# Removing spare products and normalising an attention layer's result by quarters in the tail of its loop, on one Trainium2 core

**Profile.** The page is one execution under the profiler, slowest core; times in us unless marked ns, Lnnn a source line. Parts: engine busy times, 40 slices in busy tenths (PEclk is TensorE's granted clock), DMA queues, the critical chain, the costliest instruction groups (busy, mean ns, idle before and its releaser), DMA issues.

```text
span 248.9 us, 6657 instructions
## 1 busy us (share of the span) xinstructions
PE 229.2 (92%) x2836; PEld 124.8 (50%) x2836; DVE 138.8 (56%) x247; ACT 130.5 (52%) x218; POOL 92.8 (37%) x107
## 2 busy tenths in 40 slices
PE   8989999899999979999999998899989978899994
PEld 4557545584344435655664443465667523455230
DVE  0442665436865767688313274688672075834882
ACT  2857687476364576466327465756464362312330
POOL 6000007441301339666610003776684000554861
PEclk9999999999999999999999999999999999999999
DMA  6508202323051000000000100000000006740002
GB/s 228 170 5 265 103 0 84 91 87 84 1 179 24 0 0 5 0 4 3 5 1 0 34 0 3 0 4 3 3 3 3 3 0 172 193 82 3 0 0 84
DMA packets 7035, 12.01 MB, mean 48 GB/s; under 512 B 2080, under 2 KB 4000, under 8 KB 6848
## 3 DMA queue, kind: packets, MB, share of 16 engines
q1 hardware_dynamic: 6240, 10.90, 14.3%
q10 hardware_dynamic: 576, 0.70, 0.9%
q0 software_dynamic: 192, 0.00, 0.0%
HBM read 8.82 MB, written 2.79 MB: 47 GB/s over the span
## 4 chain that ended last, share of the span: by engine, by line
PE 74%; DVE 9%; ACT 7%; issue 4%; POOL 3%; DMA 2%; ACTq 0%; DVEq 0%; POOLq 0%
PE psum L919 7%; PE psum L1118 7%; PE psum L1168 6%; PE psum L1085 6%; PE psum L927 5%; PE psum L938 4%; PE psum L1112 4%; PE psum L1257 4%; PE psum L1275 4%; PE psum L1255 3%; PE psum L1191 3%; PE psum L1002 3%; PE psum L983 3%; ACT soft L644 2%; DMA gate<-tm_rows 2%
## 5 line engine op out<-in xcount | busy, mean ns | idle before, releaser
L478 POOL TENSOR_TENSOR soft<-soft,rinv 128x512 f32<-128x512 f32 x32 | 33.3, 1042 | 24.7 <-DVE rinv L858 24.6
L644 ACT ACTIVATE soft<-psum 128x512 f32<-128x512 f32 x32 | 19.1, 598 | 29.4 <-PE psum L1168 29.4
L845 DVE TENSOR_REDUCE mx<-psum 128x8 fp32r<-128x512 f32 x32 | 21.6, 680 | 15.6 <-PE psum L1118 15.6
L919 PE MATMUL psum<-cst 128*128 128x256 f32 x96 | 24.5, 390 | 0.0
L1168 PE MATMUL psum<-cst,soft 128*128 128x128 f32 x128 | 20.8, 286 | 3.0 <-POOL soft L478 1.4
L855 DVE TENSOR_REDUCE rsum<-soft 128x8 f32<-128x512 f32 x32 | 21.5, 673 | 2.8 <-ACT soft L638 2.8
L638 ACT ACTIVATE soft<-psum 128x512 f32<-128x512 f32 x32 | 19.1, 597 | 6.0 <-PE psum L1173 6.0
L469 POOL TENSOR_SCALAR gth<-gth 128x512 f32<-128x512 f32 x16 | 9.5, 618 | 30.9 <-ACT gth L631 30.9
L919 PEld LDWEIGHTS psum<-cst 128*128 128x128 f32 x96 | 17.4, 190 | 5.4 <-issue 2.9
L1168 PEld LDWEIGHTS psum<-cst,soft 128*128 128x128 f32 x128 | 13.6, 141 | 12.4 <-ACT soft L644 6.8
L525 ACT ACTIVATE lnroom<-psum 128x512 f32<-128x512 f32 x14 | 8.4, 597 | 21.7 <-PE psum L927 21.7
(11 more groups left out here) (183 smaller groups left out, 436.9 us busy)
## 6 DMA issues: line engine op xcount, KB each, us to landing
abv<-xhop SPq DMA_DIRECT2D x8, 272.0 KB, 5.0
gth<-inv_w SPq DMA_DIRECT2D x1, 1600.0 KB, 8.8
hop<-abv SPq DMA_DIRECT2D x2, 512.0 KB, 2.6
abv<-hop SPq DMA_DIRECT2D x8, 128.0 KB, 3.0
tmw<-tm_w SPq DMA_DIRECT2D x2, 384.0 KB, 4.2
z0R<-z_rows SPq DMA_DIRECT2D x2, 256.0 KB, 3.4
z0T<-z_cols SPq DMA_DIRECT2D x1, 512.0 KB, 5.9
hop<-gate SPq DMA_DIRECT2D x1, 512.0 KB, 2.6
```

What stands on the lines that cost most here:

```text
L478: pool.tensor_tensor(PN[u % 2][:, :].rearrange("p (a k) -> p a k", k=N), E_[u % NE][:, :].rearrange("p (a k) -> p a k", k=N), rinv[:, 8 * ...
L644: nc.scalar.activation(PT[u % 2], bank[T_BANK], ACT.Copy).then_inc(sig(f"{st}_PT"), 1)
L845: nc.vector.tensor_reduce(mx[:, 8 * t:8 * t + 8], bank[t % 4].rearrange("p (a k) -> p a k", k=N), AX_X, ALU.max, negate=True).then_inc(sig ...
L919: mm(bank[b][:, 0:256], operand[:, 0:128], operand[:, 0:256], start=True, stop=True, skip_group_check=True)
```

**Timings so far.**

- median of 3 runs: 253.02 us (251.05 to 253.21)
- the profiled execution, its own time: 250.86 us
- its span, first to last instruction: 248.9 us
- mean granted TensorE clock: 0.999

**Task.**

```python
def _ln(x, w, b, eps=1e-05):
    m = jnp.mean(x, axis=-1, keepdims=True)
    v = jnp.mean(jnp.square(x - m), axis=-1, keepdims=True)
    return (x - m) * jax.lax.rsqrt(v + eps) * w + b
...
# attention layer: x = _ln(z); bias, q, k, v, gate from x; softmax over 64 keys; z = z + out
# first layer over rows, second over columns of the field
# point-wise block on the result of the second layer:
#   z = z + relu(_ln(z) @ w1 + b1) @ w2 + b2          (32 -> 128 -> 32 channels)
# involution: 5 x 5 taps, their weights made per position from relu(bn(z @ w1)) @ w2
```

**Modification.**

1. `WARM_TAIL` and `WARM_COPIES` go, and the tile `nothing` with its one clearing on VectorE.
2. `ta1_ln` and `pt_ln` are no longer done behind the loop by halves but in three parts (`TAIL_QUARTERS`): part 0 is quarters 0 and 1 together (512 columns), part 1 is quarter 2 and part 2 is quarter 3 (256 columns each). TensorE centres part 0 at the end of step 14 and averages its squares at the end of step 15, does the same for part 1 at the ends of steps 18 and 19, and for part 2 behind the loop. ScalarE squares in steps 14 and 19 and takes logarithm and exponential in steps 16 and 19; VectorE finishes part 0 in step 17 behind the residual, part 1 behind the loop's last residual, part 2 last. They use banks 0 and 1, 2 and 3, 6 and 7, each once its scores have been read. In the first layer the parts are read and written at the places that the quarters have in the field.
3. ScalarE's table with the logarithm is loaded in step 3 of each loop, behind the last tanh; the table with tanh comes back behind the first layer's part 2.
4. Behind the second layer, `hidden(0)` (the first half of the point-wise block's first product) moves into step 20, ahead of the last output projection; it waits for part 0 and for the logarithm of part 1, whose bank it overwrites. The relu instructions, `second_layer`, `hidden(1)` and the involution's first product are put in a new order, with other banks.
5. The bias projection of the second layer waits for all three parts at once; four spare products remain in front of it.

```diff
+            if name[:4] == "tail" and name[5] == "_":
+                return "tail" + name[5:], 3 * int(name[4])
...
+        HIDDEN_BANKS = (0, 1, 3, 4, 2, 5, 6, 7)
+        SECOND_BANKS = (4, 3)
...
-            return bank[(4 + n) % 8]
+            return bank[HIDDEN_BANKS[n]]
...
-        WARM_TAIL = {TILES: 2, TILES + 1: 2, TILES + 2: 2, TILES + 3: 3, TILES + 4: 4}
-        WARM_COPIES = {7: 3, 8: 6}
...
-            "ta1_ln": (z3T, x, 0, (0, 1), (2, 3), "ta1_ln", "eps5"),
-            "pt_ln": (z4T, x, 0, (0, 1), (2, 3), "pt", "eps5"),
...
+        TAIL = ((z3T, "ta1_ln", True), (z4T, "pt", False))
+        TAIL_QUARTERS = ((0, 2), (2, 3), (3, 4))
+        TAIL_CENTRE, TAIL_VAR = (0, 2, 6), (1, 3, 7)
...
+        def tail_room(buf, k):
+            m0, m1 = TAIL_QUARTERS[k]
+            return buf[:, 256 * m0:256 * m1]
...
+        def tail_bank(b, k):
+            m0, m1 = TAIL_QUARTERS[k]
+            return bank[b][:, 0:256 * (m1 - m0)]
...
+        def tail_positions(buf, s, k):
+            m0, m1 = TAIL_QUARTERS[k]
+            if TAIL[s][2]:
+                return buf.rearrange("p (n r) -> p n r", r=RB)[:, :, 4 * m0:4 * m1]
+            return by_positions(buf[:, 256 * m0:256 * m1], k)
...
+            def tail_squares(s, k):
+                act.wait_ge(sig(f"tail{s}_centered"), at(f"tail{s}_centered", k + 1))
+                nc.scalar.activation(tail_room(sq[0], k), tail_bank(TAIL_CENTRE[k], k), ACT.Square).then_inc(sig(f"tail{s}_sq"), 1)
+            def tail_deviation(s, k):
+                act.wait_ge(sig(f"tail{s}_var"), at(f"tail{s}_var", k + 1))
+                nc.scalar.activation(tail_room(logv[0], k), tail_bank(TAIL_VAR[k], k), ACT.Ln, bias=V("eps5")).then_inc(sig(f"tail{s}_logv"), 1)
+                act.wait_ge(sig(f"tail{s}_logv"), at(f"tail{s}_logv", k + 1))
+                nc.scalar.activation(tail_room(rstd[0], k), tail_room(logv[0], k), ACT.Exp, scale=-0.5).then_inc(sig(f"tail{s}_rstd"), 1)
...
             def attention(st, s):
-                layer_norm(f"{st}_ln", loaded=s == 0)
+                if s == 0:
+                    layer_norm("ta0_ln", loaded=True)
...
                         gate(1, t)
+                    if t == GB - 1:
+                        nc.scalar.preload_act_table_set("natural_log_exp_and_others")
                     if LAG_A <= t < TILES + LAG_A and (t - LAG_A) % 2 == 0:
                         values_out(t - LAG_A)
...
-            attention("ta0", 0)
-            attention("ta1", 1)
-            layer_norm("pt_ln", False)
-            act.wait_ge(sig("folded"), 1)
-            for n in range(0, 8, 2):
+                    if t == TILES - 2:
+                        tail_squares(s, 0)
+                    if t == TILES:
+                        tail_deviation(s, 0)
+                    if t == TILES + 3:
+                        tail_squares(s, 1)
+                        tail_deviation(s, 1)
+            def relu(n):
                 act.wait_ge(sig("pt_hproj"), at("pt_hproj", n + 1))
                 nc.scalar.activation(hid[n], hid_bank(n), ACT.Relu, bias=folded[:, 2:3]).then_inc(sig("pt_hact"), 1)
+            attention("ta0", 0)
+            tail_squares(0, 2)
+            tail_deviation(0, 2)
+            nc.scalar.preload_act_table_set("exp_and_others")
+            attention("ta1", 1)
+            act.wait_ge(sig("folded"), 1)
+            relu(0)
+            relu(2)
+            tail_squares(1, 2)
+            tail_deviation(1, 2)
+            relu(4)
+            relu(6)
...
             dve.wait_ge(sig("in_vec"), at("in_vec", 16))
             nc.vector.tensor_scalar(halfgb[:, :], vec[:, VEC["tm0_gb"]:VEC["tm0_gb"] + 4], 0.5, None, ALU.mult).then_inc(sig("halfgb"), 1)
@@ -801,9 +860,23 @@
             ab_product("tm1")
             tm_rest("tm1", 1, gateR, z1R, z2R, ("z1_settled", "gate1_settled"), other_weights)
+            def tail_norm(s, k):
+                w = TAIL[s][1]
+                dve.wait_ge(sig(f"tail{s}_rstd"), at(f"tail{s}_rstd", k + 1))
+                if s == 1:
+                    nc.vector.scalar_tensor_tensor(tail_room(x, k), tail_bank(TAIL_CENTRE[k], k), V(w + "_w"), tail_room(rstd[0], k),
+                                                   ALU.mult, ALU.mult).then_inc(sig("tail1_x"), 1)
+                    return
...
+                                        ALU.mult).then_inc(sig("tail0_xn"), 1)
+                dve.wait_ge(sig("tail0_xn"), at("tail0_xn", k + 1))
+                nc.vector.tensor_scalar(tail_positions(x, s, k), by_positions(tail_room(xn[0], k), k), V(w + "_w"), V(w + "_b"),
+                                        ALU.mult, ALU.add).then_inc(sig("tail0_x"), 1)
...
                                                 gate_tile(u).rearrange("p i a q -> p a i q"), av_pairs(), ALU.mult).then_inc(sig(f"{st}_og_dve"), 1)
                     if t >= LAG_OUT and (t - LAG_OUT) % GB == GB - 1:
                         residual((t - LAG_OUT) // GB)
+                    if t == TILES + 1:
+                        tail_norm(s, 0)
+                tail_norm(s, 1)
...
             attention("ta0", 0, z2T, z3T, ("z2_settled",), cols_of)
+            tail_norm(0, 2)
             attention("ta1", 1, z3T, z4T, (), rows_of)
...
                 dve.wait_ge(sig("pt_hused"), at("pt_hused", ch + 1))
...
-                relu(n)
+            relu(1)
+            relu(3)
+            tail_norm(1, 2)
             padded_result(0)
+            relu(5)
...
                 keep_warm(0 if name.endswith("lno") else 4, warm)
+            def tail_centre(s, k):
+                pe.wait_ge(sig(f"ta{s}_znew"), at(f"ta{s}_znew", k + 2))
+                if k < 2:
+                    pe.wait_ge(sig(f"ta{s}_exp"), at(f"ta{s}_exp", (13, 15)[k]))
+                mm(by_positions(tail_bank(TAIL_CENTRE[k], k), k), K("center"), tail_positions(TAIL[s][0], s, k),
+                   start=True, stop=True, skip_group_check=True).then_inc(sig(f"tail{s}_centered"), 1)
+            def tail_variance(s, k):
+                pe.wait_ge(sig(f"tail{s}_sq"), at(f"tail{s}_sq", k + 1))
+                if k < 2:
+                    pe.wait_ge(sig(f"ta{s}_exp"), at(f"ta{s}_exp", (14, 16)[k]))
...
@@ -1067,12 +1161,15 @@
             def attention(st, s, swap, ln_waits):
                 w0 = s * TAW
-                layer_norm(f"{st}_ln", ln_waits, 0 if s == 0 else None)
                 if s == 0:
+                    layer_norm("ta0_ln", ln_waits, 0)
...
                 for ch in range(2):
-                    pe.wait_ge(sig(f"{st}_ln_x"), at(f"{st}_ln_x", ch + 1))
+                    if s == 0:
+                        pe.wait_ge(sig("ta0_ln_x"), at("ta0_ln_x", ch + 1))
+                    else:
...
@@ -1196,45 +1293,61 @@
                     if t >= 2 and t % 2 == 0 and t + 3 < TILES:
                         pe.wait_ge(sig(f"{st}_exp"), at(f"{st}_exp", t))
                         scores(t // 2 + 1)
...
-                        keep_warm(0, WARM_TAIL[t])
                     if t >= LAG_OUT and (t - LAG_OUT) % GB == GB - 1:
                         out_projection((t - LAG_OUT) // GB)
-
-            attention("ta0", 0, True, ([("tm1_upd", 1)], [("tm1_upd", 2)]))
-            attention("ta1", 1, False, ([("ta0_znew", 4)], []))
-            layer_norm("pt_ln", ([("ta1_znew", 2)], [("ta1_znew", 4)]))
-            pe.wait_ge(sig("in_ptw"), at("in_ptw", 16))
+                    if t == TILES - 2:
+                        tail_centre(s, 0)
+                    if t == TILES - 1:
+                        tail_variance(s, 0)
+                    if t == TILES + 2:
+                        tail_centre(s, 1)
+                    if t == TILES + 3:
+                        tail_variance(s, 1)
+                    if t == TILES + 4 and s == 1:
...
             def hidden(ch):
-                pe.wait_ge(sig("pt_ln_x"), at("pt_ln_x", ch + 1))
+                pe.wait_ge(sig("in_ptw"), at("in_ptw", 16))
+                pe.wait_ge(sig("tail1_x"), at("tail1_x", 2 * ch + 1))
+                if ch == 0:
+                    pe.wait_ge(sig("tail1_logv"), at("tail1_logv", 2))
                 for g in range(GB):
                     mm(hid_bank(4 * ch + g), ptw[C * g:C * g + C, g * 128:(g + 1) * 128], x[C * g:C * g + C, ch * HALF:(ch + 1) * HALF],
                        start=True, stop=True, skip_group_check=True).then_inc(sig("pt_hproj"), 1)
+            attention("ta0", 0, True, ([("tm1_upd", 1)], [("tm1_upd", 2)]))
+            tail_centre(0, 2)
+            tail_variance(0, 2)
+            keep_warm(4, WARM_LN - 1)
+            attention("ta1", 1, False, ())
+            tail_centre(1, 2)
+            tail_variance(1, 2)
...
                 for g in range(GB):
-                    last = mm(bank[4 + ch][C * g:C * g + C, :], ptw[:, 512:512 + C], hid[4 * ch + g], start=True, stop=True,
+                    last = mm(bank[SECOND_BANKS[ch]][C * g:C * g + C, :], ptw[:, 512:512 + C], hid[4 * ch + g], start=True, stop=True,
...
-            hidden(0)
```

(19 more changed lines are left out.)

20 lines of the change are left out of this document (12 added, 8 removed).

**After the run.** The edit saved 4.3% of the run time.

The changed kernel took 241.13 us (median of 4 runs, 238.9 to 241.89) beside 252.04 us for the kernel before (4 runs): a ratio of 0.9565 [0.9462, 0.9667]. Two more rows of it, each beside the kernel before on one chip, gave 0.9516 [0.9458, 0.9575] and 0.9625 [0.9552, 0.9698]. Its profiled execution took 238.9 us, 11.96 less than the 250.86 of the one before; the span went from 248.9 to 237.1.

What follows compares the result with a forecast made beforehand. Spare TensorE products ahead of ready work and serial norm chains at the joints were taken as the bound; 4.8 + 6.0 + 2.9 = 13.7 us off gave 237.2 profiled, 239.3 median, range 235.5 to 245.

Steps and rivals of the forecast that it cites:

- The three terms: Savings forecast at the first joint, second joint and last stage: 4.8, 6.0 and 2.9 us.
- First joint: First layer's end, last projection to factors: projection sooner without spare products, norm chain shorter; 4.8 us won, bounds 3.6 to 5.6.
- Second joint: Second layer's end through point-wise layers to arrival of the involution's shifted copies: 6.0 us earlier, bounds 4.6 to 6.5.
- Last stage: Involution: unit 9 starts directly behind unit 6's multiplication, without spare products ahead; 2.9 us won, bounds 2.4 to 3.2.
- The loop's tail: Last loop steps: new work and ScalarE's queue replace spare products; tile 15's head product at 190.4, against 190.77 before.
- The move of `hidden`: Second layer's end: `hidden(0)` ahead of the last projection delays it from 191.7 to 193.2, costing 1.5 us there.
- Tables: Logarithm's table load in step 3 of each loop: its 1.28 us fit ScalarE's 1.66 idle; nothing lost or won.
- The sum: Whole kernel: 13.7 us off the profiled execution's 250.86, giving 237.2; 239.3 in terms of the runs' median.
- the allowance of 2.16 us: Whole kernel: the earlier runs' median, 253.02, lies 2.16 us above the profiled execution; added to the forecast.
- rival (d): Wait for the copies: clock falls and stays low through the last stage, 259 us; chance 0.04 slower, 0.03 within 1%.
- Rival (a): Behind one or both loops: clock falls without spare products, costing 3 to 6 us, 243.5 in all; chance 0.18.
- Rival (c): Joints and last stage: spare products only covered other lateness, so 2.7, 1.2 and 2.9 us don't come; 246.1, chance 0.04.

Runs made afterwards that it cites:

- Experiment 2: Kernel before without the 13 spare products in the last steps of each loop, rest untouched; 244.2 us, ratio 0.9749.
- Experiment 7: Changed kernel with `hidden(0)` behind the last output projection and ScalarE's second rectification behind the square of the norm's last part; 241.12 us, ratio 0.9558.
- experiment 9: The changed kernel measured once more, nothing altered; 242.85 us, ratio 0.9625 to the kernel before.
- experiment 3: Kernel before without the nine spare products of the last stage, behind units 7 and 8; 251.29 us, ratio 0.9984.
- experiment 5: Changed kernel with all nine spare products of the last stage put back; 242.49 us, ratio 0.9596 to the kernel before.
- experiment 8: Changed kernel with `hidden(0)` behind the last projection, ScalarE's second rectification later, and two spare products behind unit 8; 236.96 us, ratio 0.942.
- experiment 10: Repeat of experiment 8: changed kernel, `hidden(0)` behind the last projection, two spare products behind unit 8; 237.74 us, ratio 0.9442.
- experiment 11: The kernel of experiment 10 with the logarithm's table loaded in step 8 of the loop instead of step 3; 237.3 us, ratio 0.9426.
- experiment 6: Changed kernel with two spare products put behind unit 8 of the last stage, where it has none; 238.9 us, ratio 0.9476.

**Why the prediction was right, and where it was thin.**

**The three terms held.** First joint: 4.8 said, 4.9 measured; the chain from residual to factors 6.35 said, 6.24 measured, and its pieces too: logarithm and exponential of 256 columns 0.50 and 0.45 said, 0.47 and 0.42 measured. The residual of the first layer came 2.7 us sooner, as said, and that of the second 1.3, said 1.2. Second joint: 6.0 said, 6.2 measured. Last stage: 2.9 said, 3.0 measured, with unit 9 directly behind unit 6's multiplication. A strided read by TensorE, bounded by nothing and twice the product, costs nothing (0.70 us in the first layer's centre product as in the second's, 191.68).

**The loop's tail came out even, for the reason given.** Experiment 2 shows it without the new work: the second layer's last head product comes 5.5 us earlier (185.31 against 190.77), of which 3.5 were there at the first layer's last residual (126.04 against 129.55). So an empty tail is some 2 us shorter. The quarters' products and ScalarE's instructions fill most of that again: from the second projection to the last head product it is 8.45 us in experiment 2, 9.82 in the changed kernel and 10.38 before.

**The move of `hidden`** was put at 1.5 us in the second joint. Experiment 7 took it back and the store came 1.1 sooner.

**Tables.** No cost said, none found behind tile 2's copy. The rule of the Trainium skill (ScalarE: Activation LUTs, What ACT_TABLE_LOAD costs) that a drain of 1380 ns comes on top of the load is not borne out by these traces: 1.28 us of load at 156.77, and the next instruction at 158.06.

**The sum** gave 237.2 for an execution like the profiled one. The two profiles of the changed kernel whose clock held in the last stage took 237.4 and 238.9 us, both with the early fall, and the five of 16 executions with mean clocks of 0.983 to 0.993 237.4 to 239.6. That the median is 241.13 is not in the terms. It comes to lie in the range by luck, not by the allowance of 2.16 us: as far as the mean clocks tell, what the runs' median had above the profiled execution was the early fall, and the changed kernel's other executions have more on top, in the one that was profiled (experiment 9) the late fall.

**The thin step was the reason against rival (d)**: that without spare products TensorE waits there for only about 1 us, for unit 6. The wait was sized right, 0.59 to 0.86 in the changed kernel and 0.93 in experiment 3, and taken for harmless without a row that showed it so. Experiments 3, 7 and 9 show the clock falling right behind such a wait. The rival's own price was wrong the other way: the clock did not stay low for the stage, but for 6 to 8 us, 2.5 us of time and not 20. So 0.07 stood on a case of 259 us, and none on the small form of it. One of the changed kernel's three profiles shows it. Eleven of its 16 executions had a mean clock of 0.965 to 0.979, as that one had 0.977, but how many of them had the late fall is not shown: experiments 2 and 5 had such clocks with the nine products in place. The price of the lower level itself was read from the earlier trace rows, a stretch to which the profile gives a granted clock of 1.00; experiment 3 shows it at 0.50, 2.08 us against 1.13 for one accumulation.

**Rival (a)** fell for the joints that it priced: in no profile of the changed kernel is the clock lower there, nor in that of experiment 2. The fall at the start of the second loop, in experiments 5, 8, 10 and 11, comes some 20 us behind the first layer's tail and costs 0.8 us; whether the first layer's thinned tail has a part in it was not tried. **Rival (c)** fell with experiment 2: what stood behind the tail's spare products was ready.

**What to carry to other kernels.**

Before spare products are taken out or kept, ask of each group what stands behind it: products that are ready (then they cost their whole length, some 7 us here), or a wait (then they may cost nothing and hold the clock). The number that belongs in a wait is what fits it. With two instead of nine, 18 of 24 executions had a mean clock of 0.985 or more, against 4 of 16 with none, and all four profiles kept 1.00 in the last stage. By the ratios two products won some 2 us over nine or none (0.9476 against 0.9596 and 0.9516 to 0.9625, not all on one chip), and 5 us together with edit 7 on the chip where both kernels ran. And an edit that looks worthless may be paying for a clock that falls elsewhere; measure it again with the clock held.

**What the runs showed of the hardware that was not expected.**

- The clock fell to its lower level behind waits of TensorE of 0.86 to 1.80 us in the last stage, and held behind 0.59 and 0.60 us, and behind 0.61 to 0.79 with two spare products ahead of the wait; the products ahead of the wait were at the upper level. It came back after 6 to 8 us of unbroken products. Elsewhere it held behind longer waits: 1.32 us at the loops' start, in 22 cases of 26, and 0.93 us at 199.91 in the changed kernel.
- Whether the wait is short or long is decided by the transfers: SP's eight reads took 9.27 to 10.57 us to issue in executions of nearly the same program, and from ACT's store to the first reader of the copies it was 12.72 us in one profile of the changed kernel and 13.93 in that of experiment 7. A transfer that is hidden for the most part thus set how long TensorE waited, and that went with its clock. The changed kernel's three profiles have 9.27 to 9.54 us, the five with edit 6 or 7 10.37 to 10.57; whether the edits or chance did that is open.
- The profiles of experiments 5, 8, 10 and 11 show one more fall, at 148 to 160 us at the start of the second layer's loop, right behind the wait of 1.32 us (0.77 from 152 to 156 us in experiment 5); tile 2's copy comes 0.8 us later there. The kernel before and the changed kernel have the same wait and never showed the fall, and experiment 6, which has two spare products as well, did not either. All four are without the spare products of the tail; what sets them apart was not tried, and neither was what happens in the executions at 0.965, of which none was profiled.
